# A result buffer of its own, bias and residual added ahead, and the last tile by quarters of 128 columns

## The diff under test

The sum goes to `fin`, a half of `raw_scales`, which nobody reads any more by then, and `fin` is what is stored. GpSimd adds the bias to the residual in `x1b` as soon as that has landed; VectorE adds this to the scaled product. ScalarE's next copy into `att` waits for that addition in place of the store. The last tile has code of its own: the copy of `attT`, its scaling, the split into `zhi` and `zlo` and the last matmuls go by quarters of 128 columns, each with its own count; the logits and the transposed routing weights lie in `psZ`, and the out-scale product goes to `psW[0]`, right behind the in-scale products.

```diff
+        fin = raw_scales[:, 0, :]
...
-                    sp.dma_start(d["out"][bass.ds((tile - 1) * P, P), :], att[:]).then_inc(fin_out, 16)
+                    sp.dma_start(d["out"][bass.ds((tile - 1) * P, P), :], fin).then_inc(fin_out, 16)
...
             def add(tile):
 
-                pool.wait_ge(scaled, tile + 1)
-                nc.gpsimd.tensor_tensor(att[:], att[:], bias1[:], ALU.add).then_inc(biased, 1)
-                pool.wait_ge(biased, tile + 1)
                 pool.wait_ge(x1_in, 16 * (tile + 1))
-                nc.gpsimd.tensor_tensor(att[:], att[:], x1b[:], ALU.add).then_inc(fin_ready, 1)
+                nc.gpsimd.tensor_tensor(x1b[:], x1b[:], bias1[:], ALU.add).then_inc(rest_ready, 1)
...
+            def last_ffn():
+
+                tile = NT - 1
+                pe.wait_ge(att_ready, tile + 1)
+                pe.wait_ge(osc_ready, tile)
+                for c in range(DC):
+                    pe.transpose(psF[:, c * P:(c + 1) * P], att[:, c * P:(c + 1) * P], t["ident"][:]).then_inc(attT_mm, 1)
+                for c in range(DC):
+                    pe.wait_ge(attT_ready, tile + 1 + c)
+                    mm = pe.matmul(psZ[:, 0:NE], attT[:, c * P:(c + 1) * P], gate[:, c, :],
+                                   start=(c == 0), stop=(c == DC - 1))
+                mm.then_inc(logit_mm, 1)
+                pe.wait_ge(route_ready, tile + 1)
+                pe.transpose(psZ[0:KS, P:2 * P], route[:], t["ident"][:]).then_inc(routeT_mm, 1)
+                pe.wait_ge(routeT_ready, tile + 1)
+                for c in range(DC):
+                    mm = pe.matmul(psF[:, c * P:(c + 1) * P], scales[0:KS, 0, c * P:(c + 1) * P], routeT[0:KS, :],
+                                   start=True, stop=True)
+                mm.then_inc(in_mm, 1)
+                pe.matmul(psW[0][:], routeT[0:KS, :], scales[0:KS, 1, :], start=True, stop=True).then_inc(out_mm, 1)
+                for c in range(DC):
+                    pe.wait_ge(zlo_ready, tile + 1 + c)
+                    pe.matmul(psZ[:], zhi[:, c * P:(c + 1) * P], wb[:, c, :], start=(c == 0), stop=False)
+                    mm = pe.matmul(psZ[:], zlo[:, c * P:(c + 1) * P], wb[:, c, :], start=False, stop=(c == DC - 1))
+                mm.then_inc(ffn_mm, 1)
...
-            for k in range(12):
-                ffn(NT - 1, k)
+            last_ffn()
...
                     if not zero(tile):
-                        act.wait_ge(fin_out, 16 * tile)
+                        act.wait_ge(fin_ready, tile)
                     nc.scalar.activation(att[:], psW[u][:], ACT.Copy).then_inc(att_ready, 1)
...
+            for c in range(DC):
+                act.wait_ge(attT_mm, tile + DC)
+                nc.scalar.activation(attT[:, c * P:(c + 1) * P], psF[:, c * P:(c + 1) * P], ACT.Copy)\
+                    .then_inc(attT_ready, 1)
...
+            for c in range(DC):
+                act.wait_ge(z_ready, tile + 1 + c)
+                nc.scalar.activation(zhi[:, c * P:(c + 1) * P], attT[:, c * P:(c + 1) * P], ACT.Copy).then_inc(zhi_ready, 1)
+            act.wait_ge(out_mm, tile + 1)
+            nc.scalar.activation(att[:], psW[0][:], ACT.Copy).then_inc(osc_ready, 1)
...
                     nc.vector.tensor_tensor(att[:], psZ[:], att[:], ALU.mult).then_inc(scaled, 1)
+                    dve.wait_ge(scaled, tile + 1)
+                    dve.wait_ge(rest_ready, tile + 1)
+                    if not zero(tile):
+                        dve.wait_ge(fin_out, 16 * tile)
+                    nc.vector.tensor_tensor(fin, att[:], x1b[:], ALU.add).then_inc(fin_ready, 1)
...
-            body(NT - 1, 1)
+
+            tile = NT - 1
+            ffn(tile, 2)
+            lag = 2
+            for c in range(DC + lag):
+                if c < DC:
+                    part = slice(c * P, (c + 1) * P)
+                    dve.wait_ge(in_mm, tile + 1)
+                    nc.vector.tensor_tensor(attT[:, part], psF[:, part], attT[:, part], ALU.mult).then_inc(z_ready, 1)
+                if c >= lag:
+                    part = slice((c - lag) * P, (c - lag + 1) * P)
+                    dve.wait_ge(zhi_ready, tile + 1 + c - lag)
+                    nc.vector.tensor_tensor(zlo[:, part], attT[:, part], zhi[:, part].bitcast(F32), ALU.subtract)\
+                        .then_inc(zlo_ready, 1)
+            ffn(tile, 5)
```

More of the change, by code:

```diff
@@ L1345, in output_ffn @@
         scaled = sem("o_scaled")
-        biased = sem("o_biased")
+        rest_ready = sem("o_rest_ready")
         fin_ready = sem("o_fin_ready")
@@ L1408, in _ @@
             sp.wait_ge(fin_ready, NT - 1)
-            sp.dma_start(d["out"][(NT - 2) * P:(NT - 1) * P, :], att[:]).then_inc(fin_out, 16)
+            sp.dma_start(d["out"][(NT - 2) * P:(NT - 1) * P, :], fin).then_inc(fin_out, 16)
             sp.dma_start(x1b[:], d["x1"][(NT - 1) * P:NT * P, :]).then_inc(x1_in, 16)
             sp.wait_ge(fin_ready, NT)
-            sp.dma_start(d["out"][(NT - 1) * P:NT * P, :], att[:]).then_inc(fin_out, 16)
+            sp.dma_start(d["out"][(NT - 1) * P:NT * P, :], fin).then_inc(fin_out, 16)
             sp.wait_ge(fin_out, 16 * NT)
@@ L1583, in _ @@
             body(NT - 2, 0)
-            body(NT - 1, 1)
+            tile = NT - 1
+            act.wait_ge(wo_mm, NT * PARTS)
+            act.wait_ge(fin_ready, tile)
+            nc.scalar.activation(att[:], psW[1][:], ACT.Copy).then_inc(att_ready, 1)
+            for c in range(DC):
+                act.wait_ge(attT_mm, tile + DC)
+                nc.scalar.activation(attT[:, c * P:(c + 1) * P], psF[:, c * P:(c + 1) * P], ACT.Copy)\
+                    .then_inc(attT_ready, 1)
+            act.wait_ge(rneg_ready, tile + 1)
+            nc.scalar.activation(rex[:], psZ[:, 0:NE], ACT.Exp, bias=rneg[:, 0:1], accum_out=rsum[:, 0:1])\
+                .then_inc(rex_ready, 1)
+            act.wait_ge(routeT_mm, tile + 1)
+            nc.scalar.activation(routeT[0:KS, :], psZ[0:KS, P:2 * P], ACT.Copy).then_inc(routeT_ready, 1)
+            for c in range(DC):
[3 more added lines that the diff above has]
+            nc.scalar.activation(att[:], psW[0][:], ACT.Copy).then_inc(osc_ready, 1)
         @block.vector
@@ L1626, in ffn @@
                 if k == 2:
+                    logits = psZ if zero(tile, NT) and tile == NT - 1 else psF
                     dve.wait_ge(logit_mm, tile + 1)
-                    nc.vector.tensor_reduce(rneg[:], psF[:, 0:NE], AX.X, ALU.max, negate=True).then_inc(rneg_ready, 1)
+                    nc.vector.tensor_reduce(rneg[:], logits[:, 0:NE], AX.X, ALU.max, negate=True).then_inc(rneg_ready, 1)
                     dve.wait_ge(rex_ready, tile + 1)
```

## The computation

```python
# x: [64, 32, 512] after layer 0; o: attention output, 32 heads of 128
xf = (o.reshape(b, s, 32 * 128) @ Wo.T).reshape(-1, 512)
routing = softmax(xf @ gate_w.T, axis=1)                 # 8 experts
in_scale = routing @ in_channel_scale
out_scale = routing @ out_channel_scale
out = xf * in_scale @ sign(weight).T * out_scale + bias
x = x + out
```

## The kernel as it stood

| what | value |
| --- | --- |
| timed, median of 3 runs | 2637.14 us (2635.72 to 2640.85) |
| profiled execution, its own time | 2629.62 us |
| its span in the profile | 2627.8 us |
| TensorE (PE) busy | 2529.9 us, 96% |
| VectorE (DVE) busy | 1309.8 us, 50% |
| ScalarE (ACT) busy | 1331.6 us, 51% |
| GpSimd (POOL) busy | 756.3 us, 29% |
| TensorE's granted clock, mean | 0.989 |

### Profiler output for the unedited kernel

The page is one execution under the profiler, slowest core; times in us unless marked ns, Lnnn a source line. Parts: engine busy times, 40 slices in busy tenths (PEclk is TensorE's granted clock), DMA queues, the critical chain, the costliest instruction groups (busy, mean ns, idle before and its releaser), DMA issues. The chain is left out here.

```text
span 2627.8 us, 52317 instructions
## 1 busy us (share of the span) xinstructions
PE 2529.9 (96%) x15058; PEld 2141.9 (82%) x15058; DVE 1309.8 (50%) x3681; ACT 1331.6 (51%) x3856; POOL 756.3 (29%) x726
## 2 busy tenths in 40 slices
PE   6999999999998899999999999999999998999998
PEld 4555877778887798999999999999999887888886
DVE  5434555555540355555555555655565556333332
ACT  2223666666651455555565555656566555333331
POOL 5501777767770111121112112211221110101011
PEclk9999999999999999999999999999999999999998
DMA  3211333333333588888888888888888885232330
GB/s 118 83 56 56 96 95 95 112 93 95 96 117 134 182 276 267 271 271 276 270 275 272 279 271 272 270 277 276 274 277 268 280 302 184 89 111 96 103 104 36
DMA packets 366700, 484.73 MB, mean 184 GB/s; under 512 B 35584, under 2 KB 274432, under 8 KB 363952
## 3 DMA queue, kind: packets, MB, share of 16 engines
q1 hardware_dynamic: 310832, 315.66, 38.4%
q0 software_dynamic: 37376, 134.76, 14.7%
q10 hardware_dynamic: 18432, 33.56, 3.4%
HBM read 391.57 MB, written 92.27 MB: 184 GB/s over the span
## 5 line engine op out<-in xcount | busy, mean ns | idle before, releaser
L1067 PE MATMUL psS<-kst,qst 128*128 128x288 f32 (+1 forms) x2048 | 556.9, 395 | 11.6 <-DMA qst<-qT_dram 8.9
L1100 PE MATMUL psO<-pT,vst 128*128 128x128 f32 x4096 | 540.7, 275 | 0.0
L1215 DVE TENSOR_SCALAR p_sb<-p_sb,rtot 128x512 f32<-128x512 f32 x512 | 264.4, 516 | 533.6 <-PE psS L1067 531.3
L1146 ACT ACTIVATE pT<-psTp 128x512 f32<-128x512 f32 x512 | 305.6, 597 | 398.8 <-PE psTp L1085 380.5
L1100 PEld LDWEIGHTS psO<-pT,vst 128*128 128x128 f32 x4096 | 497.5, 192 | 0.0
L1132 ACT ACTIVATE p_sb<-p_sb,negm 128x544 f32<-128x544 f32 x512 | 383.1, 748 | 101.6 <-DVE negm L1202 73.3
L1067 PEld LDWEIGHTS psS<-kst,qst 128*128 128x128 f32 x2048 | 352.1, 192 | 67.5 <-DMA qst<-qT_dram 8.0
L1202 DVE CUSTOM_DVE_ANT_0 p_sb<-psS,mask 128x544 f32<-128x544 f32 x512 | 365.8, 715 | 6.4 <-PE psS L1067 6.4
L48 PE MATMUL psP<-whi,xThi 128*128 128x512 f32 x768 | 316.4, 412 | 12.8 <-ACT stage L833 9.1
L1085 PE MATMUL psTp<-ident,p_sb 128*128 128x128 f32 x2048 | 307.1, 273 | 0.0
L50 PE MATMUL psP<-whi,xTlo 128*128 128x512 f32 x768 | 302.7, 394 | 0.0
(11 more groups left out here) (183 smaller groups left out, 3325.4 us busy)
## 6 DMA issues: line engine op xcount, KB each, us to landing
kst<-kT_dram SPq DMA_DIRECT2D x1024, 128.0 KB
qT_dram<-stage SPq DMA_DIRECT2D x128, 256.0 KB, 2.3
qst<-qT_dram SPq DMA_DIRECT2D x64, 512.0 KB
oT_dram<-oT ACTq DMA_DIRECT2D x128, 256.0 KB, 3.2
raw<-oT_dram SPq DMA_DIRECT2D x32, 1024.0 KB, 6.5
wraw<-wqkv_dram SPq DMA_DIRECT2D x12, 1024.0 KB, 5.1
kTn_dram<-stage SPq DMA_DIRECT2D x32, 256.0 KB, 2.3
vn_dram<-stage SPq DMA_DIRECT2D x32, 256.0 KB, 2.0
```

The source lines that it names most:

```text
L1067: mm = pe.matmul(psS[l % 2][:, cols].rearrange("p (k n) -> p k n", n=PSIZE), qst[i][:, h * ROWS:(h + 1) * ROWS], kst[i][:, some, h, :], st ...
L1100: mm = pe.matmul(out[:, l % G4, :], vst[i][:, c, h * HD:(h + 1) * HD], pT[l % 4][:, c * P:(c + 1) * P], start=(l % G4 == 0 and c == 0), st ...
L1146: nc.scalar.activation(pT[l % 4][:], psT[l % 2][:], ACT.Copy).then_inc(pT_ready, 1)
L1215: nc.vector.tensor_scalar(p_sb[:, h, 0:L], p_sb[:, h, 0:L], rtot[:, h:h + 1], None, ALU.mult)\
```

## On the chip

About level: a run takes 0.22% less time than it did.

The kernel after the change takes 2633.24 us, the median of 20 runs (2626.96 to 2638.01); the kernel before, run beside it, takes 2638.98 us (2635.72 to 2645.82, 20 runs). The ratio is 0.9978 with a 95% interval of 0.9970 to 0.9985, so 0.22% or 5.7 us less, and with the interval 4.0 to 7.9 us.

A forecast was written before the change was run, and what follows sets the result against it. The prediction took TensorE to bound the output stage's loop and counted only the tail: 0.15 + 0.2 + 1.5 + 2.0, about 3.9 us or 0.15% less, giving 2633.2 us, range 2629.5 to 2636.5.

The forecast's parts named there:

- The time and its size: Whole kernel: 2633.2 us, about 3.9 us less; faster by over 0.2% 0.24, within 0.2% 0.73, slower 0.03.
- The end: Last tile, last multiplication to end of additions: two VectorE operations take about 1.45 us in place of 3.46, saving 2.0.
- The head: Last tile, after its last attention product: the copy into `att`, no longer held by the store, starts 0.15 us earlier.
- The router: Last tile: four quarter copies of `attT` instead of one let the router products overlap, saving about 0.2 us.
- The middle: Last tile, from the scaling on VectorE through the last products: quarters and the moved out-scale product save about 1.5 us.
- the out-scale product off the way: Last tile, before the last matmuls: the out-scale product runs while VectorE works on the quarters, saving 0.6 us.
- the overlap of the split with the matmuls: Last tile: the first pair of matmuls starts after four quarter operations, 1.2 us instead of 2.1, saving about 0.9 us.
- The clock: Last products of the last tile: denser matmuls may win back the full clock for part, up to 1.6 us more.
- The loop: Output stage's loop: TensorE, busy 26.00 of 26.00 us, covers the shortened waits, so no gain or loss was counted.
- the feared 0.7 us per tile: Loop: VectorE's addition and its wait, queued ahead of the next split, cost 0.7 us in each of 16 tiles: 2644 us.

## Looking back

### Why the prediction was right, and where it was not

The main cause of the measured gain is the shorter tail of the last tile, behind the last attention product. It took 19.2 us before and 15.0 us after, 4.2 us less; the change with the first tile's addition held back, which has the same tail, showed 15.1 us. The old tail took 18.8 us in the trace of the kernel before with only the first tile's addition moved ahead, where the clock fell later, so by the traces the gain is 3.8 to 4.2 us. Two halves make the gain. With the result buffer and the one VectorE addition alone the tail took 16.9 us; with the quarters alone 17.2 us. Their timed medians, 2637.44 and 2638.47 us against 2639.0, are within the noise; the halves are shown by the traces.

**The time and its size.** The forecast was 3.9 us less, 2633.2 us in a range of 2629.5 to 2636.5; measured were 2633.24 us and, against the kernel before beside it, 5.7 us less (4.0 to 7.9). That the median is met to a tenth is luck: the kernel before measured 2638.98 us in the longer comparison and not 2637.14, 1.8 more, and the gain was 1.8 us more than forecast. With a gain of 3.9 us it would have been 2635.1, in the range too. A gain within 0.2% was called three times as likely as a larger one; 0.22% came out, with an interval of 0.15 to 0.30% on both sides of that bound. The 4.2 us of the tail lie in the interval of the time, and the change with the first tile's addition held back, timed beside the kernel before, took 4.2 us less (2635.22 against 2639.44). So there need be no rest beyond the tail, and no trace shows one; the one trace of the change even takes back 1.4 us at the loop's entry. Single executions of the kernel before lie up to 21 us apart (2631.24 to 2652.15), and the start of the output stage alone varied from 2192.0 to 2206.4 us in eight traces.

**The end.** The step was that two VectorE operations replace a multiplication and two GpSimd additions, 2.0 us less. It held: from the multiplication to the store 3.49 us became 1.44.

**The head.** The step was that the copy into `att`, without its wait for the store, gains only 0.15 us, because the products of the last tile run on until just before it. It held: 0.17. The store before it took 2.1 us from its issue (2607.09 to 2609.18), and one could take that and both additions before it for time on the path of every tile. With the result buffer alone, which removes the wait, the kernel took 2640.21 us against 2639.0 and a turn of the loop 25.93 us as before: no gain.

**The router.** The four quarter copies were to save 0.2 us and saved 0.32. A further 0.13 between the maximum and the scaling was not foreseen, and it goes by the clock: the transpose of the routing weights took 0.30 us in place of 0.43, as the granted clock fell 5.0 us after the start of the last product and not 4.5. In the old tail that took 18.8 us the clock fell 6.0 us after it, and the transpose took 0.30 us as well.

**The middle.** The total, 1.5 us, was right (1.54), its two terms were not, and their errors cancelled: the out-scale product off the way was priced at 0.6 and is worth 0.42, the overlap of the split with the matmuls at 0.9 and is worth 1.12. With the product moved but the tile whole, the stretch from the scaling to the last multiplication took 5.96 us against 6.38. The operations of 128 columns were estimated at 0.3 us and took 0.28 to 0.29. The Trainium skill, page "VectorE: DVE Perf Modes", section "The TRN2 errata — SBUF-src ops pay a fixed extra latency per instruction", gives (N + 151) / 0.96 ns for an fp32 addition of two tensors of N columns; worked out from it for 128 columns, the estimate is 291 ns. The trace agrees: the four subtractions of two such quarters in SBUF took 280 to 292 ns.

**The clock.** The denser matmuls might have won back the full clock, up to 1.6 us more. They did not: the granted clock stayed at 0.5 (1.2 GHz) until the last of the eight and was at 1.00 (2.4 GHz) only behind them, so the last eight matmuls were as slow as before.

**The loop.** The step that missed, though it did not decide the time, is "I count nothing for the loop". For the steady turns it is right, 25.94 us against 25.93, and so the feared 0.7 us per tile did not come. At the loop's entry the moved GpSimd addition met VectorE's splits, and one of 0.41 us took 1.525. In the four traces with this meeting the granted clock then fell for some microseconds, and the entry was 1.2 to 3.2 us longer (49.8 to 51.5 against 48.3 to 48.6 us). With the addition held back in the first tile the entry took 48.3 us, as before, and the kernel 2635.22 us against 2639.44 (ratio 0.9984, 0.9974 to 0.9995), not told apart from the change itself. The kernel before with only that addition moved ahead had a 51.4 us entry, and its time was not told apart from the kernel before (1.0003, 0.9990 to 1.0016). So the slowed split belongs to the change. Whether the clock's fall does is open: the moment at which the clock had risen differs between the two groups of traces as well, and the mean cost is below what the timings resolve.

### What to carry to other kernels

Price a chain of waits at the end of a loop by what else is still running beside it: here 24 products hid all but 0.17 us of a chain of 5.6 us (from the multiplication of the tile before the last, 2603.56, to the copy of the next tile, 2609.18), while the same chain behind the last tile was paid in full. Once nothing overlaps any more, work on the end by pieces, so that the next engine starts after the first quarter, and keep only the operations behind the last result that need it. An operation moved off the path to an earlier moment should be looked at in its new place, for what runs beside it there.

### What the runs showed of the hardware

- VectorE's split of 128 x 256, with both inputs in SBUF, usually takes 0.42 us; one that met a GpSimd addition of two SBUF tensors took 1.525 us, while that addition took 1.42 us in place of some 1.30. Held back in time, the addition met later splits instead, and three of them took 2.19 us.
- An addition of 128 x 512 fp32 took 0.69 us on VectorE and, where it met no such split, 1.26 to 1.31 us on GpSimd.
- With the same wait of TensorE before it (1.68 to 1.70 us), the granted clock fell to half in four of eight traces and stayed at full in the other four. What decides it was not settled.
- In the tail the granted clock fell to half 4.5 us after the start of the last attention product in one trace and 6.0 us after it in another, with the same code there, which alone made the tail 0.4 us shorter.
